# Four unread products ahead of a scan step's B product on TensorE, in a state-space and mixture-of-experts kernel

## The chip, the cores and the metric

The kernel runs on one core of a Trainium2 chip. The metric is device time in microseconds (us). Three runs of the kernel before took 919.93, 920.02 and 921.04 us; the median is 920.02 us. The profile below is of one more execution.

## What is computed

The input is 32 sequences of 128 tokens, 4096 tokens in all. Each token gets the embedding row of its bracket level. That vector goes through one block with a selective scan (a state-space layer of width 256 with 16 states per channel) and one block with eight experts, of which each token uses two. Cut to what matters:

```python
h = level_emb[levels] * 0.15                       # 32 levels, so 32 different rows
x = _layernorm(h)
x_ssm, z = split(x @ w_in.T + b_in)
dt = softplus(x_ssm @ w_dt.T + b_dt);  Bm, Cm = x_ssm @ w_B.T + b_B, x_ssm @ w_C.T + b_C
# along the sequence, for each of 256 x 16 states:
#   s = exp(A * dt) * s + dt * Bm * x_ssm;   y = sum over states of s * Cm
y = (y + D * x_ssm) * silu(z)
h = h + layernorm(y @ w_out.T + b_out + x) * gamma + beta
# router: top 2 of 8 experts per token, capacity 1280 rows per expert and rank
h = h + sum over the two experts of gate * (gelu(_layernorm(h) @ w1[e]) @ w2[e])
return h
```

The added products take no part in this: nothing reads them.

## The kernel before

All engines have their own instruction stream, written out by hand, with semaphores between them. There are three stages: a prologue that builds tables for the 32 levels (until about 46 us), the scan phase (until about 500 us), and the expert tiles, which begin beside the last scans and run to the end.

The scan phase has 8 chunks of 512 tokens, numbered 0 to 7, and each chunk has 16 steps (g = 0 to 15), one for every 16 channels with their 16 states each: 128 partitions times two halves of 256 token pairs. A running number n = 16 * chunk + g names a step over the whole phase. For step n five engines do this:

- TensorE expands tables by one-hot products. `expand_ac` (L1653, L1654) writes the argument of the decay ("A") into `abank`, which is bank 0, and the C values into `cbank[n % 2]`, which is bank 1 or 2. `expand_b` (L1692, L1693) writes the scan's input ("B") into one of two other banks.
- ScalarE takes the exponential of A (`decay_a`, L866, which makes semaphore `a_copied` rise) and copies the C values out of PSUM (`copy_ca`, L877, `ca_copied`). There is one A bank, so the next A product waits for the decay of the one before.
- VectorE scans (L1224, `scan_done`).
- GpSimd and, in three of 16 steps, VectorE multiply the states by C (L718, L742, L1230).
- TensorE adds up the states of two steps at a time (`sum_states`, L1711, eight 512-column passes).

TensorE runs ahead: in step n it issues B of step n + 1 and A and C of step n + 2. B of step n + 1 waits for the scan of step n - 1, whose bank it takes. Between these come a chunk's single pieces: C columns (L1663), the gate z (L1669), the output projection of the chunk before (L1724, L1726, in steps 5 and 6, up to four per chunk), its router logits (L1749), the turn of its rows (L1741) and the counts (L1757, L1758). VectorE and ScalarE do the rest of the chunk before in the same steps: norms, top 2 and slots on VectorE, two norms with their table loads and the split of expert weights on ScalarE.

The instruction order of a step on TensorE is fixed by the loop `body` at the end of the listing: projections, B(n + 1), A and C(n + 2), then single pieces, then sums. TensorE issues in this order, so an instruction that waits holds all that stand behind it.

Of the kernel before, what the change touches and what calls it, by code (L numbers as in the profile page):

```python
# [16 lines left out]
P = 128  # L17
# [4 lines left out]
CHUNK = 512  # L22
# [38 lines left out]
def program(nc, x_tok, level_emb, w_inT, b_in, w_dtT, b_dt, a_log, w_BT, b_B, w_CT, b_C, d_skip,  # L61
# [5 lines left out]
    with ctx:  # L67
# [6 lines left out]
        def sem(name):  # L74
            return ctx.enter_context(nc.semaphore(name))
# [37 lines left out]
        def part(phase, n, dt=f32):  # L113
            words = n if dt in (f32, i32) else n // 2
            at = used[phase]
            used[phase] += words
            assert used[phase] <= arena_n
            a = arena[:, at:at + words]
            return a if dt == f32 else a.bitcast(dt)
# [6 lines left out]
        ac_table = part(0, T_N, f16)  # L126
# [4 lines left out]
        marks = part(0, NTOK, f16)  # L131
# [69 lines left out]
        def both_parts(n, j):  # L201
            return ring_slot(n).rearrange("p (two q k) -> p two q k", two=2, q=2)[:, :, j, :]
# [138 lines left out]
        abank, cbank, bbank = bank[0], bank[1:3], [bank[3], misc]  # L341
# [49 lines left out]
        a_ready, a_copied, ca_ready, ca_copied = sem("a_ready"), sem("a_copied"), sem("ca_ready"), sem("ca_copied")  # L391
# [20 lines left out]
        NG = NCHUNK * PG  # L412
# [29 lines left out]
        def evens(group_list, n):  # L442
            c, g = divmod(n, PG)
            return len(group_list) * c + sum(1 for k in group_list if k < g)
# [5 lines left out]
        T_PROJECT, T_BASE = (9, 10, 11, 12), 20  # L450
# [27 lines left out]
        def wait(eng, s, n):  # L478

            if not isinstance(n, int) or n > 0:  # L480
                eng.wait_ge(s, n)
# [1113 lines left out]
        def _(pe):  # L1595
            mm = nc.tensor.matmul
# [34 lines left out]
            def pairs_of(c):  # L1631
                return slice(c * PAIRS, (c + 1) * PAIRS)
# [4 lines left out]
            def small_cols(at, n):  # L1637
                return small_table[:, at:at + n]

            def expand_ac(c, g):  # L1640

                n_ = PG * c + g
                wait(pe, a_copied, a_at["A", n_, 0])
                wait(pe, ca_copied, n_ - 1)
                if g == 0 and c < 2:
                    pe.wait_ge(onehot_ready, 4 * (c + 1))
                if c == 0 and g % QG == 0:

                    pe.wait_ge(ac_ready, g // QG + 1)
                for j in range(2):  # L1650
                    cols = slice((2 * g + j) * P, (2 * g + j + 1) * P)
                    half = slice(j * PAIRS, (j + 1) * PAIRS)
                    a_last = mm(abank[:, half], ac_table[UP, cols], two_marks[:, pairs_of(c)], start=True, stop=True)  # L1653
                    c_last = mm(cbank[n_ % 2][:, half], ac_table[LOW, cols], split_marks[:, 0, pairs_of(c)], start=True, stop=True)  # L1654
                    if j == 1:
                        a_last.then_inc(a_ready, 1)
                        c_last.then_inc(ca_ready, 1)

            def expand_c(c):
                if c == 0:  # L1660
                    pe.wait_ge(s_ready, 1)
                wait(pe, a_copied, a_at["C", c, 0])
                mm(abank[:, 0:PAIRS], small_cols(SC, P), split_marks[:, 1, pairs_of(c)], start=True, stop=True).then_inc(a_ready, 1)  # L1663
# [19 lines left out]
            def expand_b(c, g):  # L1683
                n_ = PG * c + g
                if c == 0 and g % QG == 0:
                    pe.wait_ge(b_table_ready, g // QG + 1)

                bank_free("B", n_, 0)
                for j in range(2):
                    cols = slice((2 * g + j) * P, (2 * g + j + 1) * P)  # L1690
                    o = item_bank("B", n_, 0)[:, j * PAIRS:(j + 1) * PAIRS]
                    mm(o, bh_table[:, cols], pair_marks[:, pairs_of(c)], start=True, stop=False)  # L1692
                    last = mm(o, bl_table[:, cols], pair_marks[:, pairs_of(c)], start=False, stop=True)  # L1693
                last.then_inc(b_ready, 1)

            def sum_states(c, b):

                half, blk = b // 4, b % 4
                if blk == 0:
                    if c == 0 and b == 0:  # L1700
                        pe.wait_ge(s_ready, 2)

                    wait(pe, v_done, 2 * c + half)
                    mm(ybank[:, :], small_cols(SDX + half * P, P), split_marks[:, :, pairs_of(c)], start=True, stop=False)
                    mm(ybank[:, 0:PAIRS], small_cols(SCB + half * P, P), split_marks[:, 0, pairs_of(c)], start=False, stop=False)
                g0 = PG * c + 2 * b
                pe.wait_ge(odd_p, g0 + 2)
                pe.wait_ge(even_p, evens(POOL_EVEN, g0 + 2))
                wait(pe, even_v, evens(VEC_EVEN, g0 + 2))
                for m in range(4):  # L1710
                    last = mm(ybank[32 * m:32 * m + 32, :], sel[:, blk, :], both_parts(g0 + m // 2, m % 2), start=False,  # L1711
                              stop=(blk == 3))
                last.then_inc(sum_done, 1)

            def project_out(cp, j):
                if j == 0:
                    pe.wait_ge(v_done, 2 * cp + 2)
                    wait(pe, h_ready, TILES * cp)
                    if cp == E_CHUNK + 2:
                        pe.wait_ge(tiles_early, 1)  # L1720
                o = pre[:, j * HID:(j + 1) * HID]
                for half in range(2):
                    at = half * CHUNK + j * P
                    mm(o, v_sb[:, at:at + P], wo[:, half, :], start=(half == 0), stop=False)  # L1724

                mm(o, tile_cols(cp, j), small_cols(SRB, HID), start=False, stop=True).then_inc(pre_ready, 1)  # L1726

            def row_base_terms(cp):

                pe.wait_ge(t1_ready, TILES * cp + TILES)  # L1730
                for j in range(TILES):
                    last = mm(pre[:, j * HID:(j + 1) * HID], tile_cols(cp, j), small_cols(SHB, HID), start=True, stop=True)
                last.then_inc(hb_ready, 1)
# [114 lines left out]
            def body(c, main, prev, prev2):  # L1848
                if prev and not prev2:
                    pe.wait_ge(ld_g, 48)  # L1850
                for q in range(GROUPS):
                    g, odd = divmod(q, 2)
                    if (c, q) in between:
                        between[c, q]()
                    if prev:
                        for j in range(TILES):
                            if q == T_PROJECT[j]:
                                project_out(c - 1, j)
                        if q == T_BASE:
                            row_base_terms(c - 1)  # L1860
                    if odd:
                        continue
                    n_ = PG * c + g
                    sums = main and g >= T_SUM and g % 2 == 0
                    if n_ == 0:
                        expand_ac(0, 0)
                        expand_c(0)
                        expand_ac(0, 1)
                        expand_b(0, 0)
                    if sums and c == 0:  # L1870
                        sum_states(c, (g - T_SUM) // 2)
                    if n_ + 1 < NG:
                        expand_b(*divmod(n_ + 1, PG))
                    if n_ + 2 < NG:
                        expand_ac(*divmod(n_ + 2, PG))
                    for kind, cp, k in after_decay(n_ + 2):
                        if kind == "C":
                            expand_c(cp)
                        elif kind == "Z":
                            expand_z(cp, k)  # L1880
                        else:
                            turn_x2(cp, k)
                    for kind, cp, k in after_input(n_):
                        if kind == "L":
                            logits(cp)
                        else:
                            count_pairs(cp)
                    if sums and c > 0:
                        sum_states(c, (g - T_SUM) // 2)
                    if prev and g < T_SUM and g % 2 == 0:  # L1890
                        sum_states(c - 1, (g + PG - T_SUM) // 2)
# [35 lines left out]
```

## Time and profile before

| what | value |
|---|---|
| median of three runs | 920.02 us |
| profiled execution, its own time | 919.34 us |
| its span, first to last instruction | 917.6 us |
| mean granted TensorE clock over the span | 0.861 |
| TensorE (PE) busy | 702.3 us, 77% |
| VectorE (DVE) busy | 589.1 us, 64% |
| GpSimd (POOL) busy | 498.2 us, 54% |
| ScalarE (ACT) busy | 472.0 us, 51% |

Busy time counts an instruction from its start to its end. PE is the matmul part of TensorE and PEld its weight loads, which overlap. The clock is the share of full speed that the chip granted to TensorE: 1.0 is 2.4 GHz and 0.5 is 1.2 GHz, and a value between them is a stretch with some of both. A number in brackets with an arrow behind a row is the engine's idle time before the instruction and what ended it.

### The profile page before, as it was taken

How to read it: one execution, taken by the hardware profiler on the slowest of the kernel's cores; microseconds unless marked ns; L12 is line 12 of the kernel's file. 1: busy time of each engine (PE TensorE's matmuls, PEld its weight loads, DVE VectorE, ACT ScalarE, POOL GpSimd, SP SyncE). 2: the span in 40 equal slices, each digit the busy share in tenths (PEclk: the TensorE clock that was granted, in tenths of full speed). 3: DMA queues.
4: the chain of work that ended last, by engine and by line, in shares of the span. 5: the costliest groups of instructions: out<-in, count | busy, mean ns of one | idle time of the engine just before them, and what ended most of it. 6: DMA issues, size and time to landing. Idle time of an engine off the chain costs nothing.

```text
span 917.6 us, 17820 instructions
## 1 busy us (share of the span) xinstructions
PE 702.3 (77%) x5348; PEld 453.6 (49%) x5349; DVE 589.1 (64%) x1148; ACT 472.0 (51%) x791; POOL 498.2 (54%) x426
## 2 busy tenths in 40 slices
PE   3143668785876768676785778799999999999992
PEld 1011123231322324123241556688888888888882
DVE  5998789878697886978879273665543333333330
ACT  3243346645546554565634827367755555555550
POOL 3377678855978879688796406342222333222222
PEclk9995569686877868778777898989999999999997
DMA  6999801201121121211201223355533333332222
GB/s 209 279 269 272 216 12 33 60 12 47 41 68 50 36 68 56 64 43 34 65 24 43 66 70 79 86 149 141 152 61 48 48 49 52 48 51 47 47 23 23
DMA packets 63984, 74.30 MB, mean 81 GB/s; under 512 B 5895, under 2 KB 57646, under 8 KB 63664
## 3 DMA queue, kind: packets, MB, share of 16 engines
q1 hardware_dynamic: 51632, 57.90, 22.8%
q0 software_dynamic: 12288, 15.58, 10.2%
q8 instruction: 36, 0.59, 0.3%
q14 instruction: 28, 0.23, 0.1%
HBM read 31.44 MB, written 43.52 MB: 82 GB/s over the span
## 4 chain that ended last, share of the span: by engine, by line
PE 59%; DVE 21%; ACT 8%; issue 8%; DMA 1%; SPq 1%; POOL 0%; POOLq 0%; ACTq 0%; DVEq 0%
PE bank L1792 6%; PE ybank L1711 6%; PE bank L1794 6%; PE bank L1793 6%; DVE weights L1224 5%; PE pre L1724 4%; PE pre L1817 3%; PE pre L1818 3%; PE pre L1816 3%; PE ybank L1816 3%; PE ybank L1817 3%; PE ybank L1818 3%; PE bank L1653 2%; ACT arena L866 2%; PE bank L1692 2%
## 5 line engine op out<-in xcount | busy, mean ns | idle before, releaser
L764 POOL DMA_INDIRECT out<-arena x64 | 102.8, 1606 | 227.5 <-DVE arena L1523 205.7
L742 POOL TENSOR_TENSOR weights<-weights,arena 128x512 f32<-128x512 f32 x128 | 181.9, 1422 | 44.3 <-DVE weights L1230 28.7
L1792 PE MATMUL bank<-arena,weights 128*128 128x256 f16 x512 | 142.4, 278 | 15.4 <-issue 7.3
L937 ACT ACTIVATE arena<-bank 128x512 f32<-128x512 f32 x128 | 76.4, 597 | 133.5 <-PE bank L1794 129.2
L1504 DVE SCALAR_TENSOR_TENSOR arena<-arena 128x512 f16<-128x512 f32 x128 | 87.5, 691 | 85.7 <-ACT arena L941 85.5
L1793 PE MATMUL bank<-arena,weights 128*128 128x256 f16 x512 | 141.9, 277 | 0.0
L1794 PE MATMUL bank<-arena,weights 128*128 128x256 f16 x512 | 141.5, 276 | 0.0
L866 ACT ACTIVATE arena<-bank 128x504 f32<-128x504 f32 x100 | 59.3, 593 | 106.4 <-PE bank L1653 103.5
L1224 DVE TENSOR_TENSOR_SCAN weights<-arena,bank 128x512 f32<-128x512 f32 x58 | 70.2, 1210 | 57.2 <-issue 32.5
L1653 PE MATMUL bank<-arena 64*128 64x256 f16 x256 | 59.9, 322 | 54.6 <-ACT arena L866 15.7
L718 POOL TENSOR_TENSOR weights<-weights,arena 128x504 f32<-128x504 f32 x55 | 71.7, 1304 | 53.1 <-DVE weights L1224 51.3
L1711 PE MATMUL ybank<-weights,sel 128*32 128x512 f32 x512 | 97.0, 843 | 0.0
L941 ACT ACTIVATE arena<-arena 128x512 f16<-128x512 f32 x128 | 80.6, 630 | 4.9
L1816 PE MATMUL ybank<-weights,arena 128*128 x256 | 70.5, 275 | 0.1
L1818 PE MATMUL ybank<-weights,arena 128*128 x256 | 70.4, 275 | 0.0
L1817 PE MATMUL ybank<-weights,arena 128*128 x256 | 70.4, 275 | 0.0
L1817 PE MATMUL pre<-weights,arena 128*128 x256 | 69.8, 273 | 0.0
L1818 PE MATMUL pre<-weights,arena 128*128 x256 | 69.8, 273 | 0.0
L1816 PE MATMUL pre<-weights,arena 128*128 x256 | 69.8, 273 | 0.0
L1692 PE MATMUL misc<-arena 96*128 96x256 f16 x128 | 39.8, 328 | 33.4 <-DVE weights L1224 33.2
L1792 PEld LDWEIGHTS bank<-arena,weights 128*128 x512 | 50.3, 98 | 24.7 <-issue 17.1
L718 POOL TENSOR_TENSOR weights<-weights 128x504 f32<-128x504 f32 x49 | 57.7, 1178 | 8.0 <-DVE weights L1224 7.4
(284 smaller groups left out, 1595.9 us busy)
## 6 DMA issues: line engine op xcount, KB each, us to landing
dispatch_rows<-weights SPq DMA_DIRECT2D x18, 1192.5 KB, 18.2
arena<-in_w SPq DMA_DIRECT2D x64, 256.0 KB, 4.0
arena<-dispatch_rows SPq DMA_DIRECT2D x33, 265.0 KB, 2.9
out<-rows SPq DMA_DIRECT2D x8, 512.0 KB, 3.2
weights<-in_a_log SPq DMA_DIRECT2D x1, 2048.0 KB, 11.2
weights<-level_scratch SPq DMA_DIRECT2D x1, 1024.0 KB, 5.9
out<-arena POOLq DMA_INDIRECT x64, 3.8
weights<-in_w_inT SPq DMA_DIRECT2D x2, 256.0 KB, 3.1
```

The source lines that it names most:

```text
L718: g.tensor_tensor(segs(even_part(n_))[:, :, 1:], segs(odd_part(n_))[:, :, 0:SEQ // 2 - 1], segs(caslot(n_))[:, :, 1:], ALU.mult).then_inc( ...
L742: g.tensor_tensor(pair, pair, c_sb[c % 2].unsqueeze(1).to_broadcast([P, 2, PAIRS]), ALU.mult).then_inc(odd_p, 1)
L764: g.indirect_dma_start(out=out, out_offset=bass.IndirectOffsetOnAxis(tok_i[s][:, k:k + 1], 0), in_=y_sb[s][:, k, :], in_offset=None, compu ...
L1224: v.tensor_tensor_scan(odd_part(n_), aslot(n_), item_bank("B", n_, 0)[:, :], 0.0, ALU.mult, ALU.add).then_inc(scan_done, 1)
L1504: v.scalar_tensor_tensor(h_lo[s][:, 2 * b:2 * b + 2, :], g_sb[b].rearrange(pair, j=2), H_UP, h_hi[s][:, 2 * b:2 * b + 2, :], ALU.mult, ALU ...
L1711: last = mm(ybank[32 * m:32 * m + 32, :], sel[:, blk, :], both_parts(g0 + m // 2, m % 2), start=False, stop=(blk == 3))
L1792: mm(o, wh, x_T[s][:, 0, c, :], start=(c == 0), stop=False)
L1793: mm(o, wh, x_T[s][:, 1, c, :], start=False, stop=False)
L1794: last = mm(o, wl, x_T[s][:, 0, c, :], start=False, stop=(c == 1))
L1816: mm(o, hh, wh, start=(j == 0), stop=False)
L1817: mm(o, hh, wl, start=False, stop=False)
L1818: last = mm(o, hl, wh, start=False, stop=(j == 7))
```

## The change

A new function `keep_busy` issues four matmuls of 128 rows, 128 columns and 512 moving columns in 16-bit floats, all into the same C bank. It is called once in a step of chunks 1 to 7, ahead of B(n + 1), except in the two steps that hold projections (g = 5 and 6) and in the last two steps of chunk 7. That makes 14 calls in each of six chunks and 12 in the last, 96 calls and 384 matmuls. The call in step n passes n + 2, so it writes the bank that C(n + 2) takes afterwards, and it waits until ScalarE has copied C(n) out of it (`ca_copied` at n + 1). That wait was there before, but on the C product, behind B.

```diff
--- before.py
+++ after.py
@@ -1656,6 +1656,14 @@
                         a_last.then_inc(a_ready, 1)
                         c_last.then_inc(ca_ready, 1)
 
+            KEEP = 4
+
+            def keep_busy(n):
+
+                wait(pe, ca_copied, n - 1)
+                for _ in range(KEEP):
+                    mm(cbank[n % 2][:, :], ac_table[:, 0:P], marks[:, 0:CHUNK], start=True, stop=True)
+
             def expand_c(c):
                 if c == 0:
                     pe.wait_ge(s_ready, 1)
@@ -1869,6 +1877,8 @@
                         expand_b(0, 0)
                     if sums and c == 0:
                         sum_states(c, (g - T_SUM) // 2)
+                    if main and prev and g not in (T_PROJECT[1] // 2, T_PROJECT[3] // 2) and n_ + 2 < NG:
+                        keep_busy(n_ + 2)
                     if n_ + 1 < NG:
                         expand_b(*divmod(n_ + 1, PG))
                     if n_ + 2 < NG:
```

The line numbers of all TensorE functions behind it grow by eight: L1692 becomes L1700, L1711 becomes L1719, L1724 becomes L1732. Only TensorE's stream changes. The first place is its stream at the end of chunk 3 (step 15 of it), behind the C columns of chunk 4 and a sum; bank3 receives B, bank0 A and bank2 the C values. Before:

```order
L1663 MATMUL bank0<-arena 128x256 [waits a_copied]
L1711 MATMUL ybank<-weights,sel 32x512 [waits even_v,even_p,odd_p]
L1711 MATMUL ybank<-weights,sel 32x512 x3
L1692 MATMUL bank3<-arena 128x256 [waits scan_done]
L1693 MATMUL bank3<-arena 128x256
L1692 MATMUL bank3<-arena 128x256
L1693 MATMUL bank3<-arena 128x256
L1653 MATMUL bank0<-arena 128x256 [waits ca_copied,a_copied]
```

and now:

```order
L1671 MATMUL bank0<-arena 128x256 [waits a_copied]
L1719 MATMUL ybank<-weights,sel 32x512 [waits even_v,even_p,odd_p]
L1719 MATMUL ybank<-weights,sel 32x512 x3
L1665 MATMUL bank2<-arena 128x512 [waits ca_copied]
L1665 MATMUL bank2<-arena 128x512 x3
L1700 MATMUL bank3<-arena 128x256 [waits scan_done]
L1701 MATMUL bank3<-arena 128x256
L1700 MATMUL bank3<-arena 128x256
L1701 MATMUL bank3<-arena 128x256
L1653 MATMUL bank0<-arena 128x256 [waits ca_copied,a_copied]
```

Four products stand between the sum and B, and the wait for `ca_copied` is reached ahead of B. The second place is step 12 of chunk 4, where TensorE counts (bank3) and then waits for a scan. Before:

```order
L1757 MATMUL bank3<-hot,tri 128x64 [waits hot_ready,scan_done]
L1758 MATMUL bank3<-hot,ones 128x64
L1692 MATMUL misc<-arena 128x256 [waits scan_done]
L1693 MATMUL misc<-arena 128x256
L1692 MATMUL misc<-arena 128x256
L1693 MATMUL misc<-arena 128x256
L1653 MATMUL bank0<-arena 128x256 [waits ca_copied,a_copied]
```

and now:

```order
L1765 MATMUL bank3<-hot,tri 128x64 [waits hot_ready,scan_done]
L1766 MATMUL bank3<-hot,ones 128x64
L1665 MATMUL bank1<-arena 128x512 [waits ca_copied]
L1665 MATMUL bank1<-arena 128x512 x3
L1700 MATMUL misc<-arena 128x256 [waits scan_done]
L1701 MATMUL misc<-arena 128x256
L1700 MATMUL misc<-arena 128x256
L1701 MATMUL misc<-arena 128x256
L1653 MATMUL bank0<-arena 128x256 [waits ca_copied,a_copied]
```

Here the four products stand ahead of a wait that B already had.

## Rows read from the trace of the kernel before

**Rows 1.** Page, part 2: granted TensorE clock, 40 slices of 22.9 us, in tenths

```profile
PEclk9995569686877868778777898989999999999997
```

**Rows 2.** Windows: start:end, length, busy us (count) of PE, PEld, DVE, ACT, POOL; clock

```profile
126.00:500.00 374.00, 279.99 (x1701) 110.62 (x1701) 312.40 (x599) 204.51 (x355) 297.16 (x242) 0.78 0.15 46
126.00:144.00 18.00, 17.75 (x115) 7.64 (x119) 14.22 (x14) 9.91 (x20) 16.31 (x14) 0.88 0.10 30
279.40:289.60 10.20, 9.85 (x65) 2.96 (x65) 7.66 (x9) 7.31 (x15) 8.26 (x7) 0.78 0.13 39
305.50:323.90 18.40, 10.97 (x80) 4.92 (x79) 18.08 (x40) 9.87 (x17) 14.59 (x13) 0.75 0.11 36
319.40:323.90 4.50, 0.01 (x1) 0.01 (x1) 4.46 (x8) 1.38 (x3) 2.76 (x3) 0.50 0.08 30
323.90:329.10 5.20, 5.15 (x26) 1.57 (x26) 5.03 (x13) 1.10 (x3) 3.64 (x4) 0.57 0.49 151
329.10:334.70 5.60, 1.34 (x9) 0.52 (x9) 5.50 (x20) 5.02 (x7) 3.61 (x3) 0.74 0.27 73
```

**Rows 3.** Waits of PE, 126 to 500 us: total us, times, longest

```profile
PE misc L1692 <- DVE weights L1224: 29.9, 12, 4.9
```

**Rows 4.** Timeline of PE, chunk 4: start us, us, line, tiles, idle before

```profile
279.69 1.93 PE L1711 MATMUL ybank<-weights,sel 128*32 128x512 f32 x8
281.55 0.40 PE L1692 MATMUL bank<-arena 96*128 96x256 f16 x1
282.52 0.39 PE L1653 MATMUL bank<-arena 64*128 64x256 f16 x1
284.03 0.28 PE L1653 MATMUL bank<-arena 64*128 64x256 f16 x1
284.36 1.06 PE L1711 MATMUL ybank<-weights,sel 128*32 128x512 f32 x8
285.36 0.28 PE L1692 MATMUL bank<-arena 96*128 96x256 f16 x1
285.90 0.28 PE L1653 MATMUL bank<-arena 64*128 64x256 f16 x1
287.23 0.28 PE L1653 MATMUL bank<-arena 64*128 64x256 f16 x1 [0.22 <-ACT weights L866]
```

**Rows 5.** Timeline of PE: the 512-column product L1704 and its successor, both clocks

```profile
135.60 0.38 PE L1704 MATMUL ybank<-arena 64*128 64x512 f16 x1
135.82 0.27 PE L1705 MATMUL ybank<-arena 64*128 64x256 f16 x1
...
294.91 0.60 PE L1704 MATMUL ybank<-arena 64*128 64x512 f16 x1
295.32 0.41 PE L1705 MATMUL ybank<-arena 64*128 64x256 f16 x1
```

**Rows 6.** Timelines of PE and ACT, chunk 4, from the decays to the turns

```profile
289.30 0.27 PE L1654 MATMUL bank<-arena 64*128 64x256 f16 x1
290.92 0.63 ACT L866 ACTIVATE arena<-bank 128x504 f32<-128x504 f32 x1
291.60 0.65 PE L1741 MATMUL bank<-ident,rows 128*128 128x128 f32 x4 [2.03 <-ACT arena L866]
292.94 0.28 PE L1653 MATMUL bank<-arena 64*128 64x256 f16 x1 [0.25 <-ACT weights L894]
294.01 0.97 PE L1741 MATMUL bank<-ident,rows 128*128 128x128 f32 x4 [0.67 <-ACT arena L866]
```

**Rows 7.** Timelines, chunk 4: last matmul of a B product, and its scan

```profile
309.48 0.27 PE L1693 MATMUL bank<-arena 96*128 96x256 f16 x1
310.32 1.21 DVE L1224 TENSOR_TENSOR_SCAN weights<-arena,bank 128x512 f32<-128x512 f32 x1
```

**Rows 8.** Chain in order of time, chunk 5: start us, us, engine, line

```profile
353.09 2.01 PE pre L1724 x4
357.71 1.06 PE pre L1724 x4
```

## The prediction, made before the changed kernel ran

> **What bounds the kernel now.** I read the profile in this order: the clock by slices, busy time by stretches, what TensorE waits for, the order of its matmuls in one chunk, and the chain that ended last. The clock by slices [rows 1] is where to start, because the change gives TensorE work that nobody reads: all it can bring is a faster clock. From the seventh slice to the 22nd, which is the scan phase, the granted clock lies between 0.5 and 0.9; in most of the tile stage behind it, it is full. Over 126 to 500 us the mean is 0.78, and TensorE is busy for 280.0 of 374 us [rows 2]. There are thus 94 us of idle time and some low clock. Neither is worth anything where another engine sets the pace, so the question is where in a chunk TensorE does.
>
> One chunk takes some 56 us, and its stretches differ [rows 2]. Chunk 4 begins at 279.4 us with TensorE busy 9.85 of 10.2 us: stretch A, until ScalarE holds it up; then come the turns of the rows and, from 294 to 305.5 us, the projections. From 305.5 to 323.9 us VectorE is busy 18.08 of 18.40 us: stretch D. TensorE ends D idle, 0.01 us of work in the last 4.5 us, and waits there for a scan; the longest such wait is 4.9 us [rows 3]. The scan's end starts stretch E, 5.2 us in which TensorE is busy throughout at a clock of 0.57. Then ScalarE works alone (5.02 of 5.60 us) until the next chunk's A. So TensorE is on the path in A, in the projections and in E, and these begin from idle, at 1.2 GHz: the sum of eight passes (L1711) takes 1.93 us at 279.69 us and 1.06 us at 284.36 us, and between them a matmul of the A product goes from 0.39 to 0.28 us [rows 4]. The difference of the two sums is 0.87 us.
>
> **The change part by part.** It adds 96 times four products of 512 columns and a wait, and removes nothing. The price of one product is the distance from a 512-column matmul to its successor: 135.60 to 135.82 us, 0.22 us at full clock, and 294.91 to 295.32 us, 0.41 us at half clock [rows 5]. Four are 0.88 or 1.64 us, all 384 are 84 or 157 us. I take weight loads as hidden, as they are in the rows used. The 94 idle us could hold the 84, but only where the idle time stands behind the point where the four wait. They are issued ahead of B, and what TensorE mostly waits for are decays and scans behind it.
>
> The wait for `ca_copied` itself I put at nothing: the C copy follows the decay on ScalarE at once, and C behind B waits for it anyway. Behind it on TensorE stand B, A, C and the sums; VectorE waits for B, ScalarE for A. At its worst it would hold B for one ScalarE instruction, about 0.6 us.
>
> Stretch A, chunk 4. Starts on the path: six sets of four (the last step of chunk 3, steps 0 to 4). TensorE starts from idle, so I let the clock rise as late as before, 4.6 us after 279.4 us. Before, the time to the A product at 284.03 us was the C columns and the sum (2.2), B (0.97), A (0.54), B (0.97) [rows 4]. Now it is 2.2, then 1.64 for the first set, then B, three quarters of it slow; at full clock the rest of that B (0.13), A (0.33), the second set (0.88) and B (0.54, from 285.36 to 285.90 us). That is 6.4 instead of 4.6 us: +1.8. Three more sets at full clock: +2.64. A wait of 0.22 us for a decay [rows 4] takes its part: +4.2 in all. The last A product of the stretch then ends 4.2 us later than 289.57 us, but its decay began at 290.92 us only, as ScalarE had other work [rows 6]: 1.35 of this is free, +2.9. The set between the two turns costs 0.88 less the wait of 0.25 us that the next A product had: +3.5. Against this stands the gain. TensorE has no long idle stretch left in A, so what ran slow from 294.0 us runs at full clock: the second turn 0.97 to 0.65 us [rows 6], the sum -0.87, the products of 512 and 256 columns -0.3 [rows 5]. Stretch A and the projections: +2.0 us.
>
> In chunks 3, 5 and 7 the low clock lasted further, into the projections: four matmuls of L1724 took 2.01 us instead of 1.06 [rows 8]. There another 0.95 us and some of the second turn come back: +0.8.
>
> Stretch D. Of its sets those of steps 9 to 12 are hidden, since TensorE waits for ScalarE's table loads and for the scan behind them (and that of step 14 is hidden beside ScalarE's work after E). At the start of D two sets (steps 7 and 8) come before the B of a scan that began at 310.32 us, and that B ended at 309.75 us [rows 7]: 1.76 less 0.57, +1.2. This holds for chunks 4 and 6; in the others I take D at nothing, since matmuls that were slow there before speed up.
>
> Stretch E. One set stands in it (step 13). All at full clock it would be 3.2 us of old work (by the distances above: B 0.54, A 0.33, 0.4 for the next two, the sum 1.0 (284.36 to 285.36 us), B 0.54, A with its end 0.40) plus 0.88, 4.1; as slow as before with a slow set, 5.2 + 1.6 = 6.8. Since the idle time before it stays at some 3.6 us (the set ahead of the wait takes 0.9 of 4.5), I take the clock as low for some 4.4 us, as before: 6.0 instead of 5.2 us, +0.8.
>
> **A rule weighed.** The trace shows that TensorE's clock is low behind its waits: 0.50 in the 4.5 idle us and 0.57 in the 5.2 busy us after [rows 2]. The Trainium skill (TensorE: Matmul & The Clock Gate, "HAM oscillation — how this bites in real kernels") says that waits between bursts of matmuls make the clock drop again and again, and advises keeping TensorE warm. By that rule the added products are the cure, and the result is the first rival's; the trace agrees on the drop, and by my sum the cure costs more of TensorE's time on the path than it returns.
>
> The sum. Chunks 4 and 6: 2.0 + 1.2 + 0.8 = 4.0 each. Chunks 2, 3, 5, 7: 0.8 + 0 + 0.8 = 1.6 each; I count chunk 2 with these. Chunk 1: from 126 to 144 us TensorE is busy 17.75 of 18 us at a clock of 0.88 [rows 2], so there is nearly no slow work to win and no gap to use, and five sets stand there: 4.4 us, less a few tenths, 4. Together 8.0 + 6.4 + 4.0 = 18.4 us, of which I take off 2 for waits that I have not followed (TensorE has 1.3 busy of 5.6 us ahead of each A): +16. The profiled execution took 919.3 us (span 917.6), so 935.3; the median of the runs is 0.7 above it: **936 us**.
>
> **Rivals.** First, on the other side, *full clock throughout*: the sets in the idle stretches keep the clock up into A and E. Decisive is whether it is full when A and E begin. Then A loses its slow start: the first four products of work take 2.2 - 0.87, 0.88, 0.54, 0.33, 0.88, 0.54 = 4.5 us, about as before, so A is 1.9 better than above; and E is 4.1, 1.1 less than before. Chunks 4 and 6 come to 0.1 - 1.1 + 1.2 = +0.2, the other four to -1.1 - 1.1 = -2.2, chunk 1 to +3.5: -5 us, **915 us**. For it: a set streams as many columns as the B, A and C products of a step together (four times 512 against eight times 256). Against it: ahead of E and A TensorE keeps idle stretches of about 3 to 4 us.
>
> Second, *the price without the gain*: the sets come, but the clock drops as often as before, and those in A and E run at half speed where B did. Then A keeps its +3.5, D its 1.2, and E takes 6.8, +1.6: 5.1 us in each of four chunks, 6.3 in chunks 4 and 6 and 4.4 in the first, 37 us together, **957 us**. Against it: A becomes denser, and busy stretches have full clock in the tile stage [rows 1].
>
> Third, *nothing*: the sets fill idle time only, because other engines' work sets the pace where I put TensorE on the path: **920 us**. Against it speaks 9.85 of 10.2 us busy in A.
>
> **How the numbers follow.** My forecast 0.60 (a range of its own of 925 to 947), full clock throughout 0.18, the price without the gain 0.15, nothing 0.07. The range of 915 to 955 takes in the forecast, the third rival, half of the first and a third of the second. What can be told from no change is 0.2%, 1.8 us. Faster by more: the first rival, 0.18. Within: 0.07. Slower: 0.75.
>
> **What would show it.** In the profile after, the matmuls of the new line should stand 0.22 us apart in most of 384 cases, and the mean clock of the scan phase should be over 0.9. A's slow start should remain in most chunks (a first sum of 1.9 us), and E should be longer than 5.2 us. The tile stage behind should keep its length. The prediction is wrong if the first sums of the chunks take 1.0 us (first rival), if the second turn and the sum behind it still take 0.97 and 1.9 us (second), or if the decays of stretch A start no later after its begin than before (third).

## The result and the profile after

The changed kernel takes 945.28 us (median of four runs, 943.64 to 946.49) against 920.53 for the kernel before on the same chip. The ratio of the times is 1.0265, with a 95% interval from 1.0238 to 1.0292: slower, by 24.4 us of 920. The forecast was 936, in a range of 915 to 955. The profiled execution took 943.64 us, its span is 941.9 us, and the mean clock over it rose from 0.861 to 0.885.

The clock by slices on the page answers [rows 1]:

```profile
PEclk8555579987998979889898799989999999999997
```

The windows answer [rows 2], with chunk 4 some 10 us later; the columns are start:end, length, busy time (count) of PE, PEld, DVE, ACT and POOL, and then the clock:

```profile
126.00:500.00 374.00, 316.83 (x1971) 135.09 (x1967) 296.45 (x553) 197.06 (x339) 277.46 (x227) 0.91 0.14 44
288.90:303.70 14.80, 14.74 (x85) 5.08 (x85) 8.71 (x10) 9.03 (x18) 10.89 (x10) 0.79 0.11 36
317.10:338.50 21.40, 16.09 (x108) 7.27 (x104) 19.27 (x41) 10.02 (x17) 13.96 (x12) 0.86 0.09 32
338.50:344.50 6.00, 5.94 (x30) 1.87 (x30) 5.83 (x18) 1.11 (x3) 4.44 (x4) 0.64 0.43 131
344.50:350.10 5.60, 2.13 (x13) 0.91 (x14) 5.46 (x17) 5.00 (x7) 3.61 (x4) 0.96 0.26 73
```

and the waits of TensorE from 126 to 526 us answer [rows 3] (total, times, longest):

```profile
PE misc L1700 <- DVE weights L1224: 23.4, 6, 4.0
```

The scan phase got the clock that it lacked, 0.91 instead of 0.78, and TensorE is busy for 37 us more of the same 374. Stretch A of chunk 4 (second window) has 14.8 us instead of 10.2, D (third) 21.4 instead of 18.4, E (fourth) 6.0 instead of 5.2, and the stretch behind E is as before. In D VectorE was idle for 0.3 us before and is for 2.1 now: that it waits there is new. TensorE's waits for scans got shorter in total, 23.4 us instead of 29.9, as some of them are filled.

The costliest groups on the page show price and gain side by side (count, busy us, mean ns):

```profile
L1665 PE MATMUL bank<-arena 128*128 128x512 f16 x384 | 109.3, 411 | 0.0
...
L1719 PE MATMUL ybank<-weights,sel 128*32 128x512 f32 x512 | 85.3, 747 | 0.0
```

The new line is busy for 109.3 us. The sums, 512 passes as before, are down to 747 ns each.

To see where the time went I split each chunk at the first C product, the first projection, the start of the scan of step 9, the end of that of step 12, and the decay of step 15. These are differences of starts and ends in the two timelines, after less before, in us:

| chunk | A and turns | projections to scan 9 | scan 9 to 12 | E | behind E | sum |
|---|---|---|---|---|---|---|
| 1 | +3.5 | -0.5 | +1.0 | +2.8 | -0.7 | +6.2 |
| 2 | -2.0 | +2.7 | +1.7 | +1.2 | 0 | +3.5 |
| 3 | +0.8 | -1.1 | +1.7 | 0 | 0 | +1.4 |
| 4 | +2.3 | +2.0 | +0.9 | +0.8 | 0 | +5.9 |
| 5 | +2.2 | -0.5 | +1.9 | +0.5 | 0 | +4.1 |
| 6 | +0.9 | +1.6 | -1.1 | +0.5 | 0 | +1.9 |
| 7 | +1.0 | +1.7 | +0.3 | +1.1 | -1.0 | +3.1 |
| all | +8.6 | +5.9 | +6.4 | +6.8 | -1.7 | +26.0 |

The scan phase began 1.5 us earlier in this execution and the stage behind the last scan is 0.2 us shorter, so the span is 24.3 us longer. The two middle columns are stretch D: +12.2 us. The forecast had +2.4 there; by the table's boundaries, which put the 0.95 us that it won back in the projections of chunks 3, 5 and 7 into these columns too, it had -0.5.

Chunk 4 shows how D lost it. First the timeline of the changed kernel (start us, us, engine, line):

```profile
317.14 1.04 PE L1665 MATMUL bank<-arena 128*128 128x512 f16 x4
...
319.95 1.95 PE L1757 MATMUL misc<-rw,weights 128*128 128x8 f32 x16
321.75 1.35 PE L1665 MATMUL bank<-arena 128*128 128x512 f16 x4
322.90 0.42 PE L1700 MATMUL bank<-arena 96*128 96x256 f16 x1
...
324.43 1.68 PE L1719 MATMUL ybank<-weights,sel 128*32 128x512 f32 x8
326.04 1.04 PE L1665 MATMUL bank<-arena 128*128 128x512 f16 x4
326.92 0.28 PE L1700 MATMUL misc<-arena 96*128 96x256 f16 x1
...
324.05 1.22 DVE L1224 TENSOR_TENSOR_SCAN weights<-arena,bank 128x512 f32<-128x512 f32 x1 [0.74 <-issue]
327.61 1.22 DVE L1224 TENSOR_TENSOR_SCAN weights<-arena,misc 128x512 f32<-128x512 f32 x1 [1.08 <-issue]
```

and the last matmul of B(10), the B product of step 10, and the scan of step 10 in the kernel before:

```profile
311.35 0.27 PE L1693 MATMUL misc<-arena 96*128 96x256 f16 x1
...
313.76 1.21 DVE L1224 TENSOR_TENSOR_SCAN weights<-arena,misc 128x512 f32<-128x512 f32 x1
```

Before, B(10) was there 2.14 us ahead of its scan, and VectorE went from one instruction to the next. Now the scan starts as B(10) ends (the last matmul of it ends some 0.6 us after 326.92), behind 1.08 us of idle time. Between the projections and that point TensorE got 4.2 us longer: three sets of four at 0.87 or 0.88 (2.6), and 1.6 because the clock fell with the logits (L1757): the set behind them takes 1.15 to its successor, B(9) 0.99 instead of 0.53 us, A 0.54 instead of 0.33, the sum 1.61 instead of 1.00. Of the 4.2 the old lead pays 2.1; the rest is the delay. Nearly all of it was there at the scan of step 9 already, which comes 1.95 us later behind the first projection, where 1.2 was worked out: two sets (2.0) and the slow B(9) (0.5), less the lead of 0.57.

### The profile page after: what moved, and what is told of

Its sections match the earlier page's. It is cut to its first block, busy times and chain, and to the rows that moved or that the text cites. A ratio compares the mean times of both kernels' runs of the same rounds, so it can differ in the third digit from the quotient of the medians.

```text
span 941.9 us, 18588 instructions
## 1 busy us (share of the span) xinstructions
PE 758.7 (81%) x5732; PEld 486.0 (52%) x5733; DVE 595.2 (63%) x1148; ACT 474.3 (50%) x791; POOL 496.4 (53%) x426
## 4 chain that ended last, share of the span: by engine, by line
PE 65%; DVE 15%; ACT 9%; issue 8%; DMA 1%; POOL 0%; SPq 0%; POOLq 0%; ACTq 0%; DVEq 0%
PE ybank L1719 6%; PE bank L1665 6%; PE bank L1800 6%; PE bank L1801 6%; PE bank L1802 6%; PE pre L1732 4%; DVE weights L1224 3%; PE bank L1653 3%; PE pre L1824 3%; PE pre L1825 3%; PE pre L1826 3%; PE ybank L1825 3%; PE ybank L1826 3%; PE ybank L1824 3%; ACT arena L866 2%
## 5 line engine op out<-in xcount | busy, mean ns | idle before, releaser
L1665 PE MATMUL bank<-arena 128*128 128x512 f16 x384 | 109.3, 411 | 0.0
L1653 PE MATMUL bank<-arena 64*128 64x256 f16 x256 | 55.7, 302 | 41.0 <-ACT arena L866 15.2
L1719 PE MATMUL ybank<-weights,sel 128*32 128x512 f32 x512 | 85.3, 747 | 0.0
L1665 PEld LDWEIGHTS bank<-arena 128*128 128x128 f16 x384 | 32.6, 104 | 86.6 <-issue 49.3
L718 POOL TENSOR_TENSOR weights<-weights 128x504 f32<-128x504 f32 x49 | 55.8, 1138 | 16.6 <-DVE weights L1224 16.1
```

Of the source, the lines that this page charges most:

```text
L718: g.tensor_tensor(segs(even_part(n_))[:, :, 1:], segs(odd_part(n_))[:, :, 0:SEQ // 2 - 1], segs(caslot(n_))[:, :, 1:], ALU.mult).then_inc( ...
L1665: mm(cbank[n % 2][:, :], ac_table[:, 0:P], marks[:, 0:CHUNK], start=True, stop=True)
```

## The experiments

My theory after the two traces: a set costs its own length wherever less than that length is spare on TensorE, at twice the price where the clock is low; A costs what its column in the table says, and D was taken as hidden and is not. The rivals: the wait is the cost; D suffers from A's lateness; the clock, not the sets' length, decides. Times beside the ratios are the ratio's part of 920 us.

### Each stretch alone, and the wait alone

Three kernels keep the sets in some of the steps, one keeps only the waits:

```diff
# a_only
-  if main and prev and g not in (T_PROJECT[1] // 2, T_PROJECT[3] // 2) and n_ + 2 < NG:
+  if main and prev and g in (15, 0, 1, 2, 3, 4) and n_ + 2 < NG:
# d_only
+  if main and prev and g in (7, 8, 9, 10, 11, 12) and n_ + 2 < NG:
# wait_only
-  KEEP = 4
+  KEEP = 0
# ae_only
+  if main and prev and g in (15, 0, 1, 2, 3, 4, 13, 14) and n_ + 2 < NG:
```

A alone, expected:

> The sets of four stand only in steps 15 and 0 to 4, those of stretch A; the waits go with them. Theory 1 (each stretch's loss belongs to the sets that stand in it): the comparison of the two traces gives stretch A with the projections +8.6 us in all seven chunks, so 929 us; the prediction's own terms gave +11, 931 us. Theory 2 (a set's price is the same wherever it stands, so that losses go by the number of sets: 42 of 96): +11 as well, but then D must lose as much in its own run. Theory 3 (the losses in D and E are a consequence of A, which leaves ScalarE's pieces late): most of the +26, 940 us or more, with D and E longer in this run though no set stands there.

Measured: 932.08 us, ratio 1.0136 (1.0116 to 1.0155), +12.5 us. D alone, expected:

> The sets stand only in steps 7 to 12, those of stretch D. Theory 1 (each stretch's loss belongs to its own sets, and B of steps 8 to 10 lies on the path behind them): +12 us, 932 us, nearly all of it between the first projection and the scan of step 12. The prediction's term for D (+1.2 in two chunks, the sets of steps 9 to 12 hidden): +2.4, 923 us. Theory 3 (D suffers from A's lateness): less than +4, with D as long as before.

Measured: 949.23 us, ratio 1.0305 (1.0273 to 1.0336), +28 us: 42 sets cost more than all 96. The wait alone, expected:

> The four matmuls are left out and only the wait for the C copy, ahead of B, stays in all 96 places. The prediction put it at nothing: 920.5 us, within 0.2% of the kernel before. Rival: the copy comes late wherever ScalarE has tables to load or weights to split, the wait holds B there, and this is what D lost: +5 to +12 us, with TensorE's idle time ahead of B ended by ScalarE's copy.

Measured: 920.73 us, ratio 1.0015 (1.0000 to 1.0030). The wait is not the cost, as the prediction had it. A and E without D, expected:

> The changed kernel without its sets in D: steps 15, 0 to 4, 13 and 14. With the one set of E the two stretches cost, by the runs so far, A's +13 (from the kernel with A's sets alone) and by the prediction +0.8 for each of six chunks: 937 us, D as before. Then D's sets cost only 8 us in company of A's, against 29 alone, and A's sets win the rest back in D. Rival (E's set costs nothing or gains, as it shortens the idle time ahead of E): 932 us, D's sets 13 us in company. Rival 2 (the slow stretch of D is a consequence of any set ahead of it): D longer than before here too, 945 us.

Measured: 931.26 us, ratio 1.0103 (1.0055 to 1.0151), +9.5 us. With E's sets the time is no longer than without them (1.0136), so E's set costs nothing that these runs can tell, though E itself is 0.8 to 1.8 us longer per chunk in this trace. The two traces show why: in chunks 2 to 7 E's set makes E 6.0 us longer in sum, and the stretch from the C product to the first projection 4.5 us shorter. D's sets cost 1.0265 / 1.0103, 1.6%, 15 us (10 to 20 with both intervals), in company of the others, and 28 alone. The theory is right that D is a large term, and wrong that the stretches add up: the sets of A and E together save some 13 us of what D's sets cost. Part of it is the clock in the projections: the first four of their products take 2.08 us in chunks 2 to 7 of the kernel with D's sets alone, and 1.13 in those of the changed kernel. The rows of the kernel with D's sets alone, chunk 4, show another part:

```profile
319.17 2.50 PE L1757 MATMUL misc<-rw,weights 128*128 128x8 f32 x16
321.53 1.87 PE L1665 MATMUL bank<-arena 128*128 128x512 f16 x4
...
324.72 1.94 PE L1719 MATMUL ybank<-weights,sel 128*32 128x512 f32 x8
...
324.34 1.22 DVE L1224 TENSOR_TENSOR_SCAN weights<-arena,bank 128x512 f32<-128x512 f32 x1 [1.56 <-issue]
328.45 1.22 DVE L1224 TENSOR_TENSOR_SCAN weights<-arena,misc 128x512 f32<-128x512 f32 x1 [1.62 <-issue]
```

Here the clock falls within the logits, which take 2.50 us instead of 1.95, and the set and the sum behind them run slow; the logits take 2.49 to 2.63 us in all six chunks that have them. VectorE waits 1.6 us ahead of each of two scans. Worked out from the timelines, VectorE's idle time ahead of the scans of steps 9 to 13 is, in the mean of chunks 2 to 7, 0 us in the kernel before and with A's and E's sets, 1.5 us in the changed kernel and 3.2 us here.

### Which sets of D, and the logits

```diff
# d_late
+  if main and prev and g in (9, 10, 11, 12) and n_ + 2 < NG:
# no_7_8
+  if main and prev and g not in (T_PROJECT[1] // 2, T_PROJECT[3] // 2, 7, 8) and n_ + 2 < NG:
# d_logits (on d_only) and after_logits (on the changed kernel)
-  def logits(cp):
+  def logits(cp, n):
+      if n < NG:
+          wait(pe, ca_copied, n - 1)
...
       for j in range(TILES):
...
+          if n < NG:
+              mm(cbank[n % 2][:, :], ac_table[:, 0:P], marks[:, 0:CHUNK], start=True, stop=True)
...
-  logits(cp)
+  logits(cp, n_ + 3)
```

Steps 9 to 12 alone, expected:

> As the kernel with sets in steps 7 to 12 alone (949 us), but without those of steps 7 and 8, which stand on both sides of the router logits. Theory 1 (what D loses is the slow clock that begins with the logits, and two sets in the middle of it): the logits take 1.95 us again instead of 2.5, B of step 9 comes at its old place, and steps 9 to 12 fit beside VectorE as the prediction had it: at most +4, 920 to 924 us. Rival (every set of D stands on the path at its own price, wherever it is): four of six sets remain, two thirds of +29, 939 us.

Measured: 927.73 us, ratio 1.0073 (1.0047 to 1.0099), +6.7 us. That is over the 4 us of theory 1 and far below the rival's 19. Steps 7 and 8, the neighbours of the logits, thus make some 21 of D's 28 us where no other set stands. Four more products among the logits, expected:

> As the kernel with sets in steps 7 to 12 alone (949 us), with four more unread products between the logits, one behind each token tile. Theory 1 (the logits, 16 products of 8 columns, are what the clock falls at, and the slow stretch behind them is D's loss): with wide products among them the clock stays up, the set, B and the sum behind them run at full speed, and more work takes less time: 0.88 us per chunk dearer, some 2.5 to 3 us per chunk won back, 934 to 940 us. Rival (a set costs its own length on the path, the clock apart): +0.9 per chunk more, 954 us.

Measured: 940.27 us, ratio 1.0215 (1.0163 to 1.0267): 8 us less than without them, at the upper end of theory 1's forecast (934 to 940). The end of the logits and the set behind them in chunk 4:

```profile
318.52 0.51 PE L1759 MATMUL misc<-rw,weights 128*128 128x8 f32 x4
318.88 0.38 PE L1763 MATMUL bank<-arena 128*128 128x512 f16 x1
319.09 1.02 PE L1665 MATMUL bank<-arena 128*128 128x512 f16 x4
319.95 0.28 PE L1700 MATMUL bank<-arena 96*128 96x256 f16 x1
```

The set takes 0.86 us to its successor, where it took 1.66. In all six chunks it is at full clock, and more work took less time. VectorE's idle time ahead of the scans of steps 9 to 13 falls from 3.2 to 0.8 us. So with D's sets alone the slow clock at the logits was a part of the loss, at least these 8 of 28 us. In the changed kernel itself, expected:

> The changed kernel with all its sets, and four more unread products between the logits. In the changed kernel the set behind the logits ran slow in four of the six chunks looked at. Theory 1 (part of what the change loses in D is the slow clock that starts at the logits): these sets run at 0.22 us a product, the stretch behind the projections becomes 1.5 us shorter in those chunks, and 0.4 us longer in the others for the added products: 5 us less than the changed kernel, 938 to 941 us. Rival (in company of A's sets the slow clock no longer matters, the sets' own length does): 0.4 us per chunk more, 948 us.

Measured: 951.06 us, ratio 1.0358 (1.0319 to 1.0397), by the ratios 8.6 us more than the changed kernel (4 to 13 with both intervals). Theory 1's forecast falls here. The set behind the logits runs at full clock in four chunks, and there the stretch from the first projection to the scan of step 9 is 2.0 us shorter in sum than in the changed kernel. In the two others (4 and 6) the logits with their products take 3.06 us, and that stretch is 4.4 us longer in sum (16.8 us in each). The mean of VectorE's idle time in D stays near 1.5 us. Why the clock fell in these two is open, and the profiled execution is only 3.4 us longer than that of the changed kernel, so it doesn't show where the rest of the 8.6 us went. The changed kernel without steps 7 and 8, expected:

> The changed kernel without the sets of steps 7 and 8 alone; those of A, of steps 9 to 12 and of E stay. Theory (D's loss in company of the others lies with the two sets around the logits, as it did in the kernels with sets in D alone, where they made 21 of 28 us): most of the 14 us between the changed kernel and the one without D's sets comes back, 932 to 936 us, and the stretch from the first projection to the scan of step 9 is near 13 us in every chunk, where the changed kernel has 14 to 16. Rival (in company the sets of steps 9 to 12 cost as much, each pushing a B ahead of a scan): no more than a third comes back, 940 us or more.

Measured: 937.28 us, ratio 1.0200 (1.0173 to 1.0226). It lies between the two: 6 us of the 15 come back (2 to 9 with both intervals). The stretch up to the scan of step 9 is 12.8 to 13.4 us in chunks 2 to 7, as the theory had it, but the sets of steps 9 to 12 still cost 9 us (1.0200 against 1.0103, 4 to 14 with both intervals); in the two traces it is 8.8 us, between the scan of step 9 and the end of that of step 12. The scans of step 10 of chunk 4, first in this kernel, then in the one without any of D's sets:

```profile
323.52 1.22 DVE L1224 TENSOR_TENSOR_SCAN weights<-arena,misc 128x512 f32<-128x512 f32 x1 [0.46 <-issue]
324.66 0.16 DVE L1320 TENSOR_REDUCE top<-lg 128x4 f32<-128x32 f32 x1
324.86 1.85 DVE L1322 TENSOR_TENSOR eq<-lg,top 128x32 f32<-128x32 f32 x1
...
325.55 1.10 POOL L718 TENSOR_TENSOR weights<-weights 128x504 f32<-128x504 f32 x1
```

```profile
321.72 1.21 DVE L1224 TENSOR_TENSOR_SCAN weights<-arena,misc 128x512 f32<-128x512 f32 x1
322.85 0.16 DVE L1320 TENSOR_REDUCE top<-lg 128x4 f32<-128x32 f32 x1
323.05 0.19 DVE L1322 TENSOR_TENSOR eq<-lg,top 128x32 f32<-128x32 f32 x1
...
324.03 1.43 DVE L1327 SCALAR_TENSOR_TENSOR hot<-cs,eq 128x32 bf16<-128x32 f32 x1
324.30 1.10 POOL L718 TENSOR_TENSOR weights<-weights 128x504 f32<-128x504 f32 x1
```

VectorE waits 0.46 us for B(10), and then a small instruction of it takes 1.85 instead of 0.19 us. B(10) is late although only one set stands ahead of it in D: behind the logits the sum takes 1.93 us, where it took 1.07 before, and the set 1.36. From this scan to the next it is 5.11 instead of 3.66 us. The long instruction ends at 326.71 us, beside the GpSimd multiplication that ends at 326.65, and in the other kernel L1327 takes 1.43 us and ends at 325.46 beside one that ends at 325.40. From 126 to 526 us of these two traces, 100 small VectorE instructions (0.3 us or less at their shortest) took over 0.3 us longer, and all end within 0.1 us of the end of a GpSimd multiplication: 49 in the kernel without steps 7 and 8, 51 in the one without any of D's sets. So small VectorE instructions get longer beside GpSimd's work, and as often without a late B. That a late scan costs more than its wait because other instructions then meet that work fits these rows; no run separates it.

### Products in the waits instead of ahead of B

These kernels have no sets of four. They put long pieces where TensorE waits, and test what the clock alone is worth:

```diff
# bridge_e: the first piece only; bridges: 11 and 13; full_clock: 18, 13 and the products among the logits
+  if main and prev and g == 12:
+      keep_busy(n_ + 2, 11)
   if n_ + 1 < NG:
       expand_b(*divmod(n_ + 1, PG))
# full_clock2 only
+  if main and prev and g == 10:
+      keep_busy(n_ + 2, 8)
   if n_ + 2 < NG:
       expand_ac(*divmod(n_ + 2, PG))
# bridges, full_clock: g == 14 alone
+  if main and prev and g in (3, 14) and n_ + 3 < NG:
+      keep_busy(n_ + 3, 13 if g == 14 else 8)
```

The two pieces, expected:

> No sets of four. Instead two long pieces per chunk in places where TensorE is idle before stretches E and A: 11 unread products in step 12 ahead of B (idle 4.5 us there before), and 13 in step 14 behind the A and C products (idle 3.5 us there before). Theory (the clock is slow at the start of E and A because of the idle time ahead of them, and each slow start costs what its own columns take longer): E goes from 5.2 towards 3.2 us, the first sum of A from 1.93 to 1.06 us, the four projection products of chunks 3, 5 and 7 from 2.01 to 1.06: 2 to 3.5 us per chunk, 15 to 24 us in all, 897 to 906 us. Rival 1 (a filler in idle time is worth nothing, as ScalarE and VectorE set the pace on both sides): 920 us within 0.3%. Rival 2 (the pieces start at the low clock, take 0.41 us a product, 4.5 and 5.3 us, and run over the end of the wait): E begins 0.3 us and A 2 us late, +10, 930 us.

Measured: 914.45 us, ratio 0.9922 (0.9887 to 0.9957), -7 us. E is at 3.23 or 3.24 us in four of six chunks, the first sum of A takes 1.06 or 1.07 us in all six, but less than half of the expected gain arrives: in chunks 3 and 4 the logits are slow (2.5 us), and D is longer by 1.2 and 2.4 us. One piece alone, expected:

> Only the 11 unread products in step 12, in the idle time ahead of E; nothing in step 14. Theory (E's length is set by its clock, and A is not touched): E goes from 5.3 to 3.2 us in six chunks, 12 us less, 907 us, with the first sum of A still at 1.93 us and the stretch from the projections to the scan of step 12 as before. Rival 1 (time won in E is lost at the next wait, as in chunk 4 of the kernel with both long pieces, where the stretch behind the projections grew by 1.9 us): at most 5 us less, 915 us. Rival 2 (nothing, since ScalarE's pieces behind E set the pace): 920 us with the stretch behind E longer by what E lost.

Measured: 921.82 us, ratio 0.9991 (0.9968 to 1.0014): nothing. E did fall to 3.23 or 3.24 us in three of six chunks, but what it gained went elsewhere, in the way of rival 1 and more than it had forecast. Chunk 3's E and the start of chunk 4:

```profile
267.24 2.54 PE L1665 MATMUL bank<-arena 128*128 128x512 f16 x11
272.75 1.07 PE L1719 MATMUL ybank<-weights,sel 128*32 128x512 f32 x8
...
280.90 1.93 PE L1719 MATMUL ybank<-weights,sel 128*32 128x512 f32 x8
...
310.07 2.69 PE L1757 MATMUL misc<-rw,weights 128*128 128x8 f32 x16
```

E's sum is at full clock (1.07 us), A's first sum is slow again, and the logits of chunk 4 take 2.69 us, where they took 1.95 before. With the logits covered, expected:

> No sets of four; the two long pieces in the idle time, 18 products in step 12 and 13 in step 14, and four products between the logits. Theory (the clock is lost at three places, the wait ahead of E, the wait ahead of A and the logits, and a filler at one of them alone only moves the loss): E 3.2 us in all six chunks, A's first sum 1.06 us, logits 2.3 instead of 2.5 us and full clock behind them: some 2.5 us per chunk, 902 to 909 us. Rival 1 (the slow stretch moves to the waits left, ahead of the first turn and in step 10): 914 us, as with the two pieces alone. Rival 2 (VectorE and ScalarE set the pace and the long pieces overrun their waits): 920 us or more.

Measured: 910.97 us, ratio 0.9912 (0.9886 to 0.9939), -8 us. That lies between the theory's 902 to 909 us and rival 1's 914, and can't be told from the two pieces alone (0.9922). In chunks 3 and 6 the logits with their products were slow all the same (3.3 or 3.4 us instead of 2.34), and the stretch up to the scan of step 9 takes 15.1 us there, 13.1 to 13.5 in the others. With two more waits filled, expected:

> As the kernel before this one, with eight more products in each of two further waits: behind the A product of step 3, ahead of the first turn (2.0 us of idle time), and in step 10 ahead of A (2.2 us). Theory (a wait of 2 us is long enough to bring the slow clock, in the projections or in the sum of step 10): another 0.5 to 1 us per chunk, 898 to 906 us. Rival (these waits cost no clock, and the added products stand on the path in step 10, where the wait for the C copy ends late): 3 to 8 us more than the kernel with fewer.

Measured: 905.18 us, ratio 0.9853 (0.9821 to 0.9885), -13.5 us. This version beats both kernels, and the one ahead of it too (by 0.6%, 0.2 to 1.0% with both intervals). Its windows, of the whole scan phase and of the first 7 us of chunk 4 from the C product on:

```profile
126.00:500.00 374.00, 323.25 (x2129) 143.54 (x2128) 323.55 (x616) 215.66 (x372) 305.24 (x252) 0.95 0.16 50
272.70:279.70 7.00, 6.33 (x53) 2.26 (x57) 6.90 (x11) 5.69 (x12) 5.90 (x6) 1.00 0.06 21
```

and the first sum of that chunk in the timeline:

```profile
272.92 1.07 PE L1717 MATMUL ybank<-weights,sel 128*32 128x512 f32 x8
```

It issues 316 unread products in waits and 24 among the logits, nearly as many as the changed kernel's 384, and its clock is 0.95. By the same split as in the table, A and the turns are 14.6 us shorter than before and E 7.9, and D 5.2 longer.

## Why the prediction was right and wrong

- *The price of a product.* 0.22 us apart was right for 325 of 384 (distance to the successor below 0.25 us); 45 stand 0.35 to 0.45 apart, as in the first sets of A and behind the logits.
- *The clock.* Over 0.9 was right: 0.91. The first sum of a chunk was to stay slow: it takes 1.83 to 1.94 us in chunks 3 to 7 and 1.06 or 1.07 in 1 and 2. The second turn was to return to 0.65 us: it takes 0.66 each of the seven times. The first four projection products of chunks 3, 5 and 7 were to come down too: they take 1.13 us instead of 2.08.
- *Stretch A and the projections.* 11.2 us was forecast (+2.0 twice, +0.8 four times, +4); A's sets alone give 12.5. By the boundaries of the table, with the 0.95 us of three chunks left to the next column, 14 was forecast: the trace of A's sets alone has 13.3, and with E's sets beside them it is 8.7 (8.6 in the changed kernel), a gain that the sum did not have. Chunk 4's A product at the end of the stretch comes 4.6 us later (14.8 instead of 10.2), where +4.2 was worked out; the slow start lasted longer than assumed, into the second set (1.21 us instead of 0.88). The step holds for A's own sets in sum, not chunk by chunk: chunk 2 has -2.0 us, and -1.5 with the waits alone.
- *Stretch E.* 6.0 us in chunk 4, as worked out. As a term of the sum it was too large: 4.8 us was taken, and the runs with and without E's sets don't differ by anything that can be told: what E lost came back in A. Nor are the 2.8 us of chunk 1 in the table the sets' doing: with the waits alone that stretch has 4.39 us and the kernel before 1.03, at equal times of the kernels.
- *Stretch D.* This is the step that failed: "those of steps 9 to 12 are hidden", and "in the others I take D at nothing". D was put at 2.4 us and measured 15 (10 to 20), and the sets of steps 9 to 12, put at nothing, cost 9 of them (4 to 14). The reason given was that TensorE waits further down, for ScalarE's table loads ahead of A(12) and for the scan ahead of B(13). These waits stand behind B(9) and B(10), so they give back nothing to the scans that need these. There the cover is how early B comes, and for the scan of step 10 of chunk 4 that lead was 2.14 us. Three sets and a slow stretch use up 4.2.
- *The low clock in D.* I took the sets of D at 0.88 us, and the matmuls that were slow there before as speeding up. The clock falls with the logits in four of six chunks (2, 4, 5 and 7), and the set there takes 1.03 to 1.66 us instead of 0.86. It had done so before in chunks 3, 5 and 7, where the B behind the logits ran slow, as in this row of chunk 3 (0.27 us in chunks 2, 4 and 6):

```profile
253.40 0.42 PE L1693 MATMUL bank<-arena 96*128 96x256 f16 x1
```

- *The sum.* The forecast had 16.0 us for A and E, 2.4 for D, and took off 2 for waits not followed. The runs give 9.5 for A and E together and 15 for D. So the total of +16 came as near to +24 as it did because A and E were 6.5 too dear and D 12.6 too cheap. That is luck: two errors in opposite directions.
- *The rivals.* Full clock throughout did not come (first sums of 1.9 us); the price without the gain did not come either (second turn 0.66 us). The tile stage kept its length (0.2 us).

The rule weighed: the runs show a clock of 0.95 and a gain of 1.5% where the unread products stand in TensorE's waits, and a loss of 2.65% where they stand ahead of B at a clock of 0.91. The Trainium skill (TensorE: Matmul & The Clock Gate, "HAM oscillation — how this bites in real kernels") names the waits between bursts as what costs clock; the runs agree with that for the waits ahead of E and A, and add that the place of the filler decides the sign.

## What to carry to other kernels

Cover has a size: before counting added work as hidden behind a busy engine, measure for each consumer how early its input comes (here 0.57 and 2.14 us) and compare that lead with the added length. Filler that keeps a clock up belongs behind the last instruction that others wait for, in the wait itself, and not ahead of work on the path; and it pays to look at every place where the clock falls: filling one alone moved the loss here (0.9991), two gave 0.9922 and five 0.9853.

## What was not expected of the hardware

The granted clock fell while TensorE worked: in the 16 logit products of 8 columns each (2.50 instead of 1.95 us, D's sets alone), and not when 512-column products stood between them in that kernel. In both, TensorE had waited 0.67 us for ScalarE, one product ahead of them. In the changed kernel the same products did not always keep it up (3.06 us for the same piece in two of six chunks against 2.34 in the others); what differs there is open. And a low clock that was removed at one place turned up at another: with E filled alone, the logits ran slow in five of six chunks (2.08 to 2.79 us), where they took 1.95 us in all before.
